# A perceiver block in one launch: another order for the first row tile, and bias vectors computed in column groups

## The diff under test

Five things change. (1) The two bias vectors are each computed as four matmuls (one for every 128 of the inner dimension) that write to four different groups of 32 output rows, and not as sums in one place; the column vector and bq.bk then come from small matmuls that add the four groups, and the row vector from one matmul with a column that holds 1 at rows 0, 32, 64, 96. These stand behind a2(0). (2) a2(1) is taken apart and put between a3(0) and a6(0), in a bank of its own. (3) The first body has its own order on TensorE: a3(1) ahead of a7(0), a4(1) within it, a5(1) around b1(0), then a1(2), and then q, k and v of tile 0. a7(0) goes to another bank, and its input to a buffer of its own. (4) ScalarE, VectorE and GpSimd lists follow; the splits of Wv and of Wout and a_norm(2) move. (5) In every tile VectorE may begin its rotation on q when q is there, without waiting for k.

```diff
+            def row_parts(dst, bias_col, w):
+
+                for k in range(DK):
+                    last = nc.tensor.matmul(dst[HD * k:HD * k + HD, :], vec[:, bias_col + k:bias_col + k + 1].broadcast_to([P, HD]),
+                                            w[:, k, :], start=True, stop=True)
+                last.then_inc(s["p_vec"], 1)
+
             pe.wait_ge(s["consts_in"], 16)
             a1(0)
-            for it in range(DK):
-                for k in range(DK):
-                    nc.tensor.matmul(psA1[:, it:it + 1], Wk[:, k, it * P:(it + 1) * P], vec[:, V_BQ + k:V_BQ + k + 1],
-                                     start=(k == 0), stop=(k == DK - 1))
-            pe.wait_ge(s["p_prod"], 1)
-            for k in range(DK):
-                last = nc.tensor.matmul(psA1[:, 4:5], ones, prod[:, k:k + 1], start=(k == 0), stop=(k == DK - 1))
-            last.then_inc(s["p_vec"], 1)
-
-            def u_row():
-
-                for k in range(DK):
-                    last = nc.tensor.matmul(psM, vec[:, V_BK + k:V_BK + k + 1].broadcast_to([P, P]), Wq[:, k, :],
-                                            start=(k == 0), stop=(k == DK - 1))
-                last.then_inc(s["p_vec"], 1)
-
-
-            def a2(n, parts=range(DK)):
+            row_parts(psM, V_BQ, Wk), row_parts(psA1, V_BK, Wq)
+
+            def fold_vectors():
+
+                pe.wait_ge(s["p_prod"], 1)
+                pe.wait_ge(s["p_vece"], 1)
+                for it in range(DK):
+                    nc.tensor.matmul(psM[:, it:it + 1], cb_rows[:, it * P:(it + 1) * P], quarter[:, :], start=True, stop=True)
+                nc.tensor.matmul(psM[:, 4:5], ones, bqbk_part[:, :], start=True, stop=True).then_inc(s["p_vec"], 1)
+                pe.wait_ge(s["p_vece"], 2)
+                nc.tensor.matmul(psTb, quarter.broadcast_to([P, P]), u_rows, start=True, stop=True).then_inc(s["p_vec"], 1)
+
+
+            def a2(n, parts=range(DK), bank_q=psA0):
                 wait(pe, "a_t1e", n + 1)
                 for et in parts:
                     for k in range(DK):
-                        last = nc.tensor.matmul(psA0[:, et * P:(et + 1) * P], Mqk[:, k, et * P:(et + 1) * P],
+                        last = nc.tensor.matmul(bank_q[:, et * P:(et + 1) * P], Mqk[:, k, et * P:(et + 1) * P],
                                                 z1T[:, k * P:(k + 1) * P], start=(k == 0), stop=(k == DK - 1))
...
                 wait(pe, "ctxT_in", 16 * (n + 1))
-                wait(pe, "a_x1", n)
+                if isinstance(n, int) and n == 1:
+                    pe.wait_ge(s["a_mx"], 1)
+                else:
...
+            def a7_first(pieces):
+
+                pe.wait_ge(s["a_t6h"], 1)
+                for k in pieces:
+                    last = nc.tensor.matmul(psB1, UT[:, k * P:(k + 1) * P], WvT[:, k, :], start=(k == 0), stop=(k == DK - 1))
+                if DK - 1 in pieces:
+                    last.then_inc(s["a_o"], 1)
 
 
...
 
-            def body(i, first=False, last=False):
-
-                b1(i)
-                if first:
-                    pe.wait_ge(s["w_lo"], 3 * DK)
-                    pe.wait_ge(s["filled"], 4)
-                    pe.wait_ge(s["p_me"], DK + 1)
-                else:
-                    b6(i - 1)
-                b2qk(i), a3(i + 1)
+            def body(i, last=False):
+
+                b1(i), b6(i - 1), b2qk(i), a3(i + 1)
                 last or a1(i + 2)
                 b2v_begin(i), a4(i + 1), b2v_end(i), a5(i + 1), b3(i), a6(i + 1)
                 last or a2(i + 2, range(1))
                 b4(i)
-                if first:
-                    pe.wait_ge(s["w_lo"], 4 * DK)
                 if last:
                     c1(0), a7_part(i + 1, range(2)), b5(i), a7_part(i + 1, range(2, DK)), c1(1)
                 else:
-                    a7(i + 1), b5(i), a2(i + 2, range(1, DK))
-                if first:
-                    pe.wait_ge(s["w_lo"], 5 * DK)
+                    a7_part(i + 1, range(DK)), b5(i), a2(i + 2, range(1, DK))
+
+            def body_first():
+
+                a3(1)
+                pe.wait_ge(s["wv_in"], 16)
+                a7_first(range(2)), a4(1), a7_first(range(2, DK)), a5(1, range(3)), b1(0), a5(1, range(3, DK)), a1(2)
+                pe.wait_ge(s["b_t1e"], 1)
+                pe.wait_ge(s["w_lo"], DK)
+                qkv(0, range(2))
+                pe.wait_ge(s["a_t1e"], 3)
+                a6(1), qkv(0, range(2, DK)).then_inc(s["b_qk"], 1)
+                pe.wait_ge(s["w_lo"], 2 * DK)
+                qkv(1).then_inc(s["b_qk"], 1)
+                pe.wait_ge(s["w_lo"], 3 * DK)
+                b2v_begin(0), b2v_end(0), a2(2, range(1))
+                pe.wait_ge(s["filled"], 4)
+                pe.wait_ge(s["p_me"], DK + 1)
+                b3(0), a2(2, range(1, 2)), b4(0)
+                pe.wait_ge(s["w_lo"], 4 * DK)
+                a7_part(1, range(DK)), b5(0), a2(2, range(2, DK))
+                pe.wait_ge(s["w_lo"], 5 * DK)
 
             pe.wait_ge(s["p_me"], DK)
-            a2(0), u_row()
-            pe.wait_ge(s["p_vece"], 1)
-            a3(0), a1(1), a4(0)
-            pe.wait_ge(s["wv_in"], 16)
-            a5(0), a6(0), a7(0, first=True), a2(1)
...
-            act.wait_ge(s["p_vece"], 1)
+            act.wait_ge(s["p_vece"], 3)
             a2(0)
-            act.wait_ge(s["p_vec"], 2)
-            copy(urow, psM, "p_me")
+            act.wait_ge(s["p_vec"], 4)
+            copy(urow, psTb, "p_me")
...
 
             a1(1), a3(0), a4(0)
             act.wait_ge(s["wqkv_in"], 16)
-            weights(0, 4), a5(0), a6(0, first=True), weights(4, 12)
+            weights(0, 5), a5(0), a2(1, psB0), a6(0, first=True), weights(5, 12), a3(1), a4(1)
             for k in range(DK):
                 copy(WvHi[:, k, :], WvT[:, k, :], "w_hi")
-
-            def body(i, first=False, last=False):
+            b1(0), a5(1), a1(2), a6(1), b2(0), b2v(0), b3(0)
+            act.wait_ge(s["wloop_in"], 32)
+            for k in range(DK):
+                copy(WoutHi[:, k, :], Wout[:, k, :], "w_hi")
+            b5(0), a2(2)
+
+            def body(i, last=False):
...
             dve.wait_ge(s["x0_in"], 16)
             a_norm(0)
             dve.wait_ge(s["p_vec"], 1)
-            v.tensor_scalar(cbs[:, :], psA1[:, 0:4], XSCALE, None, ALU.mult)
-            v.tensor_scalar(bqbk[:, :], psA1[:, 4:5], XSCALE, None, ALU.mult).then_inc(s["p_vece"], 1)
-            dve.wait_ge(s["p_vece"], 1)
+            v.tensor_copy(cb_rows, psM).then_inc(s["p_vece"], 1)
+            dve.wait_ge(s["p_vec"], 2)
+            v.tensor_copy(u_rows, psA1).then_inc(s["p_vece"], 1)
+            dve.wait_ge(s["p_vec"], 3)
+            v.tensor_scalar(cbs[:, :], psM[:, 0:4], XSCALE, None, ALU.mult)
+            v.tensor_scalar(bqbk[:, :], psM[:, 4:5], XSCALE, None, ALU.mult).then_inc(s["p_vece"], 1)
+            dve.wait_ge(s["p_vece"], 3)
             dve.wait_ge(s["p_me"], DK + 1)
             a_rowc(0)
...
 
-            weights(0, 9), a_out(0), b_norm(0), weights(9, 12)
...
-                b_state(i), a_low(i + 1)
-                if first:
-                    for k in range(DK):
-                        dve.wait_ge(s["w_hi"], 4 * DK + k + 1)
-                        v.tensor_tensor(WoutLo[:, k, :], Wout[:, k, :], WoutHi[:, k, :].bitcast(F32), ALU.subtract
-                                        ).then_inc(s["w_lo"], 1)
-                b_div(i)
+                b_state(i), a_low(i + 1), b_div(i)
                 if last:
                     b_lin_low(i), a_out(i + 1), b_norm(i + 1)
...
-            body(0, first=True)
+            b_low(0)
+            for k in range(DK):
+                dve.wait_ge(s["w_hi"], 3 * DK + k + 1)
+                v.tensor_tensor(WvLo[:, k, :], WvT[:, k, :], WvHi[:, k, :].bitcast(F32), ALU.subtract).then_inc(s["w_lo"], 1)
+            a_low(1), b_turn(0), b_rope(0), b_feat(0), a_rowc(2), b_state(0)
+            for k in range(DK):
+                dve.wait_ge(s["w_hi"], 4 * DK + k + 1)
+                v.tensor_tensor(WoutLo[:, k, :], Wout[:, k, :], WoutHi[:, k, :].bitcast(F32), ALU.subtract).then_inc(s["w_lo"], 1)
+            b_div(0), a_out(1), b_norm(1, lin=0)
```

More of the change, by code:

```diff
@@ L156, in build @@
         UThi = over("UThi", "qbuf", 2048, [D])
+        UT = qbuf[:, 2048:2560]
         UTlo = over("UTlo", "qbuf", 2560, [D])
@@ L168, in build @@
         opTlo = over("opTlo", "stage", 7 * D, [D])
-        expoT = UT = QT
+        expoT = QT
         U = score
@@ L210, in build @@
         ve2, rstd2, mhalf2 = small("ve2", 2), small("rstd2", 2), small("mhalf2", 2)
-        cbs, bqbk, prod = small("cbs", 4), small("bqbk", 1), small("prod", 4)
+        cbs, bqbk, vectors = small("cbs", 4), small("bqbk", 1), small("vectors", 6)
         btmp, beta = small("btmp", 1), small("beta", 1)
+        prod, bqbk_part, quarter = (vectors[:, lo:hi] for lo, hi in ((0, 4), (4, 5), (5, 6)))
```

(78 more changed lines are left out.)

## The program it belongs to

```python
def _L0_xattn_ref(q_in, k_in, v_in, phi_risk, phi_prio, phi_impl, Wq, bq, Wk, bk, Wv, bv, beta_risk, beta_prio, beta_impl):
    Q = q_in @ Wq.T + bq          # q_in = layernorm(x)
    K = k_in @ Wk.T + bk          # k_in = v_in = context, 16 x 512 x 512
    V = v_in @ Wv.T + bv
    att = jnp.einsum('bsd,btd->bst', Q, K) * scale
    att = att + beta_risk * phi_risk + beta_prio * phi_prio - beta_impl * phi_impl
    w = jax.nn.softmax(att, axis=-1)
    return jnp.einsum('bst,btd->bsd', w, V)
x = x + xattn(layernorm(x), ctx, ...)
x = x + linear_attention(layernorm(x))     # rotary q, k; elu + 1 features; state per batch row
x = x + ffn(layernorm(x))                  # causal attention over 16 steps, router, 16 experts
```

## The kernel as it stood

| what | value |
|---|---|
| median of three runs | 695.98 us (693.3 to 697.17) |
| the profiled execution, its own time | 696.79 us |
| its span | 694.6 us |
| TensorE (PE) matmul busy | 659.0 us, 95% |
| VectorE (DVE) busy | 434.1 us, 62% |
| ScalarE (ACT) busy | 284.1 us, 41% |
| GpSimd (POOL) busy | 102.7 us, 15% |
| chain that ended last | PE 61%, issue 27%, DVE 7% |
| b1(1), the first TensorE work of the loop over tiles 1 to 6, begins | 91.03 us from the start |
| second tile's ctx_nat (the context of its a5), issued and landed | 51.55 us, 7.8 us later |
| second tile's ctx_tr (the context of its a3), issued and landed | 41.66 us, 7.9 us later |
| third tile's ctx_tr, issued and landed | 82.07 us, 9.4 us later |
| a2(1), 32 matmul records at granted clock 1.00 | 3.73 us |
| a7(0) ends, b1(0) begins | 57.4 and 61.14 us |
| rotation of k, sum, minimum, exponent and features of tile 0 | 1.42, 1.22, 0.69, 1.05 and 1.23 us |
| Wqkv, issued and landed | 17.04 us, 22.9 us later |

### One profiled run, no edit

The page is one execution under the profiler, slowest core; times in us unless marked ns, Lnnn a source line. Parts: engine busy times, 40 slices in busy tenths (PEclk is TensorE's granted clock), DMA queues, the critical chain, the costliest instruction groups (busy, mean ns, idle before and its releaser), DMA issues.

```text
span 694.6 us, 11480 instructions
## 1 busy us (share of the span) xinstructions
PE 659.0 (95%) x4115; PEld 513.7 (74%) x4115; DVE 434.1 (62%) x1050; ACT 284.1 (41%) x686; POOL 102.7 (15%) x107
## 2 busy tenths in 40 slices
PE   6978999999999999999889878999999999999997
PEld 2826677675857766889768776888888888888885
DVE  0047766556565646867675664876767676777763
ACT  0134413222121327532643333555555555555550
POOL 0022020101102000000201550311111111111110
PEclk9899999999999999999999799999999999999999
DMA  8959947244260600121500896988888888888734
GB/s 291 425 201 367 288 201 258 75 182 149 108 239 18 257 1 1 60 102 34 231 1 1 280 312 172 375 297 289 293 287 291 283 285 287 287 284 285 258 90 172
DMA packets 34088, 144.38 MB, mean 208 GB/s; under 512 B 9748, under 2 KB 11668, under 8 KB 27276
## 3 DMA queue, kind: packets, MB, share of 16 engines
q1 hardware_dynamic: 28860, 132.97, 52.4%
q0 software_dynamic: 5200, 11.03, 7.2%
HBM read 123.16 MB, written 21.05 MB: 208 GB/s over the span
## 4 chain that ended last, share of the span: by engine, by line
PE 61%; issue 27%; DVE 7%; POOL 3%; ACT 1%; DMA 1%; POOLq 0%; DVEq 0%; SPq 0%
PE bank L805 21%; PE bank L824 5%; PE bank L814 4%; PE bank L826 4%; PE bank L825 4%; PE bank L424 3%; PE bank L774 2%; PE bank L433 2%; PE bank L760 1%; PE bank L611 1%; POOL x_all L1129 1%; PE bank L612 1%; PE bank L613 1%; POOL rstd L1111 1%; PE bank L535 1%
## 5 line engine op out<-in xcount | busy, mean ns | idle before, releaser
L805 PE MATMUL bank<-scratch,stream 128*128 128x160 f32 x1024 | 145.0, 303 | 3.9 <-DVE scratch L1613 2.3
L805 PEld LDWEIGHTS bank<-scratch,stream 128*128 128x128 f32 x1024 | 142.7, 192 | 6.6 <-DVE scratch L1613 2.6
L1643 DVE TENSOR_TENSOR w2lo<-stream,w2hi 128x512 fp32r<-128x512 f32 x128 | 87.7, 685 | 38.6 <-ACT w2hi L1067 38.5
L1067 ACT ACTIVATE w2hi<-stream 128x512 fp32r<-128x512 f32 x128 | 77.1, 615 | 0.0
L824 PE MATMUL bank<-w2hi,h1hi 128*128 128x512 f32 x128 | 52.1, 407 | 0.4 <-ACT scratch L1073 0.4
L1178 POOL DMA_INDIRECT acc<-late,tokens x15 | 20.3, 1354 | 205.8 <-DVE late L1631 205.8
L1645 DVE TENSOR_TENSOR h1lo<-scratch,h1hi 128x128 fp32r<-128x128 f32 x128 | 37.4, 292 | 21.0 <-ACT h1hi L1075 21.0
L826 PE MATMUL bank<-w2hi,h1lo 128*128 128x512 f32 x128 | 50.1, 391 | 0.0
L825 PE MATMUL bank<-w2lo,h1hi 128*128 128x512 f32 x128 | 49.7, 388 | 0.0
L879 ACT ACTIVATE stage<-bank 128x512 f32<-128x512 f32 x18 | 10.8, 598 | 86.7 <-PE bank L424 84.4
L1111 POOL TENSOR_TENSOR rstd<-ve,mhalf 128x1 f32<-128x1 f32 x24 | 13.2, 549 | 217.2 <-DVE ve L1201 217.2
(11 more groups left out here) (243 smaller groups left out, 1214.8 us busy)
## 6 DMA issues: line engine op xcount, KB each, us to landing
stream<-w SPq DMA_DIRECT2D x32, 2048.0 KB, 8.3
stream<-ctx_tr SPq DMA_DIRECT2D x8, 2048.0 KB, 7.6
stream<-ctx_nat SPq DMA_DIRECT2D x8, 2048.0 KB, 7.7
dispatched<-stageB SPq DMA_DIRECT2D x1, 5120.0 KB, 28.8
late<-dispatched SPq DMA_DIRECT2D x15, 256.0 KB
stream<-wqkv SPq DMA_DIRECT2D x1, 3072.0 KB, 22.9
stage<-phi SPq DMA_DIRECT2D x8, 256.0 KB, 7.4
acc<-x_all SPq DMA_DIRECT2D x1, 2048.0 KB, 7.4
```

Of the source, the lines that this page charges most:

```text
L805: last = nc.tensor.matmul(bank[2 + f % 2][:, 0:CAP], W1[q][:, k, f * P:(f + 1) * P], bufT[q][:, k, :], start=(k == 0), stop=(k == DK - 1))
L1067: nc.scalar.activation(w2hi[:, f, :], W2[q][:, f, :], ACT.Copy).then_inc(s["m_w2hi"], 1)
L1643: v.tensor_tensor(w2lo[:, f, :], W2[q][:, f, :], w2hi[:, f, :].bitcast(F32), ALU.subtract).then_inc(s["m_w2lo"], 1)
```

## Timing with the edit

New time over old: 0.9936, so faster.

The kernel after took 691.02 us (median of six runs, 689.5 to 691.76) against 695.88 us for the kernel before (six runs, 693.3 to 697.17): a ratio of 0.9936, 95% interval 0.9913 to 0.9958, or 4.9 us less. The profiled executions have spans of 694.6 and 689.0 us, 5.6 us apart, so some 0.7 us of that difference is the choice of execution. The kernel before was timed twice more beside the experiments, with medians of 694.27 us (17 executions) and 694.78 us (7), so the gain by medians is 3.3 to 4.9 us. Executions of one kernel differ by the clock that TensorE was granted over the whole span: of those 17, six at a mean of 0.980 took 696.22 to 696.66 us and eight at 0.983 took 693.73 to 694.27 us. The profile of the kernel before is of one at 0.980, that of the kernel after of one at 0.982; five of its six executions are at 0.982 or 0.983 (690.78 to 691.76 us) and one at 0.988 (689.5 us).

A forecast was written before the change was run, and what follows sets the result against it. TensorE was taken as the bound where the change acts, then the first tile's softmax, norm and splits chain. Bias vectors 6 us, first tile 1.5 to 2 us: 696.0 - 7.5 = 688.5 us, range 684.5 to 692.5.

The forecast's parts named there:

- Column groups side by side, about 1.8 us: Bias vectors ahead of a2(0): four groups of 32 columns run side by side, so the row parts cost about 1.8 us.
- a3(0) 6 us sooner: Bias vectors, first tile: a3(0) starts near 32 instead of 37.96 us, 6 us sooner.
- The first tile keeps 1.5 to 2 us more: First tile, 38.0 to 63.6 us: of 7 to 8 us to fill, the new order keeps 1.5 to 2 us.
- b1(1) wait "as before": End of the first tile: b1(1) waits for the norm behind a7(1), as before; one limit on the filling.
- The 1.4 us of a5(0) at a slow clock: First tile: a further 1.4 us is a5(0) at a lower clock, counted within the 7 to 8 us to fill.
- The second tile's context is there in time: Second tile's context transfer: asked for some 6 to 7 us earlier, lands in under 8, so in time.
- The loop and all behind it shift as a whole: Loop and all behind it: bound by TensorE, so they shift as a whole, 696.0 - 7.5 = 688.5 us.
- the early rotation on q gives nothing: Every tile: VectorE's early rotation on q gains nothing, as v and a3 follow k on TensorE.

## Looking back

### Why the prediction was right in its range and wrong in one step

(Stages a1 to a7 are a tile's cross attention and b1 to b6 its linear attention; the number in brackets is the tile.) The forecast was 688.5 us, 7.5 us less: 6 us from the bias vectors and 1.5 us from the new order of the first tile. 691.02 us were measured, 4.9 us less, inside the range of 684.5 to 692.5. The main cause of the measured gain is the bias vectors: from the first tile's transposes (a1(0)) to its scores (a3(0)) the kernel takes 8.73 us instead of 15.26. With that part alone the kernel took 692.15 us against 694.27 (ratio 0.9945, 0.9919 to 0.9971); with the new order alone 694.89 us against 694.27 (ratio 1.0005, 0.9986 to 1.0024). About 2.3 us of the 6.5 were lost again between a3(0) and b1(1), where the loop over tiles 1 to 6 begins: 0.6 us to the new order and the rest to TensorE's clock. The range was wide enough, 8 us, to hold the result without the gain of the order, so lying inside it says nothing for that step.

- **Column groups side by side, about 1.8 us.** Right: 1.92 us for both vectors, in place of 4.71 and 1.84 us of one-column matmuls ahead of a2(0) and 3.60 us of row vector behind it.
- **a3(0) 6 us sooner.** Right: 6.5 us from a1(0). The forecast's own terms add to 31.3 us for the start of a3(0), 6.6 us sooner, and were rounded to 32. The slow clock accounts for 3.4 us of the old 15.26 (15.26 times 0.22, at a mean granted clock of 0.78), the lesser work for 3.2. In the kernel with the new order and the old vectors the same instructions took 13.63 us at 0.87, 4.9 us more than the new ones, so the clock's share is 1.8 us in one execution and 3.4 in another. That the size came out so near is in part luck with the execution that was profiled.
- **The first tile keeps 1.5 to 2 us more.** This is the step that failed. I took 7 to 8 us of waiting and slow clock (7.1 and 1.4 us add to 8.5) as room to be filled, and kept 1.5 to 2 us beside the chains that stay. Instead a3(0) to b1(1) went from 53.07 to 55.37 us. The waits stayed at 7.3 us where they had been 7.4: those of the softmax went (a4(0) 1.39 us, a5(0) 0.73, a6(0) and a7(0) 0.78 each) and so did the 1.83 us ahead of q, while new ones came at b3(0) (2.29), a1(2) (1.05), a3(1) and b1(1) (0.80 each), a2(1) (0.69) and b1(0) (0.54, before 0.16). The forecast had b1(1) wait "as before"; before, it did not wait. TensorE has the same work in the first tile in either order, and the chains of VectorE and ScalarE, above all rotation, exponent and features behind k, are as long; work that is moved ahead to fill one wait is missing at the next. With the new order alone the waits added to 7.4 us as well. With matmuls of constants in the longer waits, so that the clock stayed at 1.00, the new order took 52.22 us and the old one, both with the new bias vectors, 51.59: a cost of 0.6 us, in one execution of each, where I forecast a gain.
- **The 1.4 us of a5(0) at a slow clock.** I counted it as room the new order could win back. It only moved: in the kernel after, half of a2(1) took 3.64 us (2.05 in the kernel with the new order and old vectors), and b3(0) with its transposes 3.24 us instead of 1.83. With the bias part alone a5(0) took 6.06 us, and a3(1) came 1.55 us later behind b1(0) than before, at a granted clock of 0.83. Filling the waits gave 4.2 us back there and 3.2 us in the full change.
- **The second tile's context is there in time.** Right: it was asked for at 44.80 us instead of 51.55, and a5(1) at 54.98 us didn't wait for it. The third tile's context was issued at 75.72 us instead of 82.07, and a3(2) didn't wait either.
- **The loop and all behind it shift as a whole, and the early rotation on q gives nothing.** Right as far as it shows: b1(1) to the end is 603.60 us, before it was 603.57, in two executions. In the other kernels it is 603.72 to 605.02 us, and no run has the early rotation by itself.
- **Not in the forecast:** a1(0), behind 32 records of TensorE which the change doesn't touch, began at 21.30 us and not at 22.70. It is 1.4 us of the 5.6 between the two profiled executions and no gain of the change; across seven profiles of seven kernels this point lies anywhere from 21.30 to 22.70 us. The records themselves show why. They begin 0.85 us apart at first and 0.43 us apart later, and the step comes at 11.97 us in the kernel before and at 9.28 us in the kernel after. TensorE's weight loads in the kernel before, one for each record:

```profile
10.43 0.34 PEld L433 LDWEIGHTS bank<-qbuf 128*128 128x128 f32 x1 [0.52 <-issue]
11.28 0.34 PEld L433 LDWEIGHTS bank<-qbuf 128*128 128x128 f32 x1 [0.52 <-issue]
11.97 0.19 PEld L433 LDWEIGHTS bank<-qbuf 128*128 128x128 f32 x1 [0.35 <-issue]
12.40 0.19 PEld L433 LDWEIGHTS bank<-qbuf 128*128 128x128 f32 x1 [0.24 <-issue]
```

That is 2.7 us more at half the rate, which costs about 1.35 us. The profile gives the granted clock as 1.00 in this stretch; it is the spacing that shows the half rate.

Executions of one kernel lie up to 3.7 us apart (bias part alone, 689.39 us at a mean granted clock of 0.985 and 693.10 us at 0.980), and still 2.7 us with its waits filled (687.21 us at 0.987, 689.88 us at 0.985). The longer ones have the lower clock; why it falls more often in one execution than in another remains open. The granted clock falls in other stretches too: from 320 to 400 us it is 0.74 in one 20 us slice of the kernel before, and 0.83 in two slices of the kernel after. No experiment changed those stretches.

### What to carry to other kernels

Vectors times matrices are worth doing as wide matmuls over all column groups and added up later: 1.92 us of them and 2.4 us of small matmuls that add the groups (0.95, 0.36 and 1.10 us) replaced 6.6 us of one-column matmuls and 3.6 us of the row vector, and the clock stayed at 1.00 up to a3(0). Before reordering a stage to fill waits, add up the waits that the moved work covered in its old place; if TensorE's work and the other engines' chains stay the same, the sum can stay too, as here (7.4, 7.3 and 7.4 us in three kernels). A gain of a few microseconds should be read by stretches, between the same two instructions and with the granted clock beside them, since a slow-clock stretch of 1 to 2 us can move from one wait to another and hide it.

### What the runs showed of the hardware

**A TensorE that is busy can still lose its clock.** In the kernel before, from 22.70 to 29.40 us, it executes four transposes and then 40 records of one-column matmuls without a gap, and the clock granted is 0.71 (length, PE busy, ..., PEclk, DMA, GB/s):

```profile
22.70:29.40 6.70, 6.70 (x45) 6.70 (x44) 0.00 (x0) 1.09 (x2) 0.00 (x0) 0.71 1.01 423
29.40:34.50 5.10, 5.10 (x34) 5.10 (x35) 0.23 (x2) 0.00 (x0) 0.00 (x0) 0.72 1.06 450
```

The slow clock outlasts them: it is 0.72 in a2(0), which does full-width work. Read in slices of 1 us the clock is 1.00 until 25 us and 0.50 from 26 to 32 us, with TensorE busy throughout. With the new order and the old vectors the one-column records ran at 1.00, and the clock fell only behind them, within a2(0):

```profile
22.09:26.91 4.82, 4.82 (x46) 4.82 (x44) 0.00 (x0) 1.09 (x2) 0.00 (x0) 1.00 1.04 431
26.91:32.19 5.28, 5.28 (x34) 5.28 (x34) 0.23 (x2) 0.00 (x0) 0.00 (x0) 0.68 1.04 438
```

All five kernels without those one-column matmuls kept 1.00 from a1(0) to a3(0), with transfers as dense (432 to 440 GB/s, against 410 and 434 in the two kernels with them). **Waits of about 1 us go with falls as well:** behind waits of 1.15, 1.39 and 0.73 us, with 1.1 us of work or less between them, a5(0) took 6.06 us in one kernel, and behind waits of 1.42, 1.39 and 0.73 us 5.06 us in another, where it takes 3.65 us at full clock. With small matmuls in those waits it took 3.65 us, and the granted clock was 1.00. What a fall costs depends on when it comes: the same 16 records of a2(1), behind the same two waits of some 0.7 and 1.1 to 1.4 us, took 3.64 us once and 2.05 us twice. The Trainium skill's page "TensorE: Matmul & The Clock Gate", in the section "What's actually happening", says that the gate's observation runs free and isn't started anew by the kernel. The traces agree: the first 32 records, the same in all seven kernels, go from 0.85 to 0.43 us apart at 9.28 us in one profile, at 11.97 us in another and in between in the rest.
